# One VectorE operation per score tile, weights loaded within the last batch, and written-out blocks, in an attention and mixture-of-experts kernel

## The edit

A score tile's 512 columns go through one VectorE instruction: its second operand is an access pattern of two pieces of 256 columns, the tile's window and a run of zeros (`FAR_ZEROS`) at the end of the arena, so that the maximum covers near and far columns, and `mrest` and its join go. The expert weights are laid out expert by expert and loaded as the windows of each step of the last batch come free; the gathered rows lie beyond the windows, and the order of rows and the first four gathers move into the last batch's steps. The loops over blocks and tiles (`rounds`) are written out on every engine.

```diff
@@ -102,6 +102,7 @@
         win_flat = arena[:]
         win = arena[:, 0:NQ * HI * EPITCH].rearrange("p (a n c) -> p a n c", a=NQ, n=HI)
 
+        FAR_ZEROS = ARENA - EPITCH
         kept = sb("kept", [P, NB, TB, D], F32)
         kept_flat = kept[:].rearrange("p b j d -> p (b j d)")
         opsq_n, opsk_n = NQ * QH * L // 2, NQ * QH * L
@@ -138,9 +139,8 @@
         relx = sb("relx", [HD, NREL], F32)
         relp = sb("relp", [HD, 3, NREL], BF16)
         rel_ops = sb("rel_ops", [KROWS, NREL], BF16)
-        dump = sb("dump", [P, 2, 2 * P], BF16)
+        dump = sb("dump", [P, 2, L], BF16)
         mwin = sb("mwin", [P, HI], F32)
-        mrest = sb("mrest", [P, HI], F32)
         mhigh = sb("mhigh", [P, HI], BF16)
         mparts = sb("mparts", [P, 2 * HI], F32)
         mrow = sb("mrow", [2 * HI, P], BF16)
@@ -202,18 +202,23 @@
 
 
         at = 0
-        wgu, at = carve(win_flat, at, (KT, NE + 1, 2 * FFN_I))
+        wgu, at = carve(win_flat, at, (NE + 1, KT, 2 * FFN_I))
+        wgu_end = at
+        wgu = wgu.rearrange("p e k i -> p k e i")
         wdn, at = carve(win_flat, at, (NE + 1, D))
-        xs, at = carve(win_flat, at, (XS, D))
         xsT, at = carve(win_flat, at, (2, KT, P))
         egate, at = carve(win_flat, at, (2, FFN_I))
         hid, at = carve(win_flat, at, (2, FFN_I))
         hidT, at = carve(win_flat, at, (2, P))
         ysb, at = carve(win_flat, at, (XS, D))
+        cout, at = carve(win_flat, at, (XS, D))
+
+        WINDOW = HI * EPITCH
+        assert at <= NQ * WINDOW
+        xs, at = carve(win_flat, NQ * WINDOW, (XS, D))
         cy2, at = carve(win_flat, at, (XS, D))
-        cout, at = carve(win_flat, at, (XS, D))
         cs, at = carve(win_flat, at, (LS, D))
-        assert at <= ARENA
+        assert at <= FAR_ZEROS
         cy1 = xs
         o2T_flat = o2T[:].rearrange("p k l -> p (k l)")
         cf, at = carve(o2T_flat, 0, (2, D))
@@ -318,15 +323,9 @@
         def rounds(eng, total, emit, size=XS):
 
             assert total % size == 0 and total >= size
-            for u in range(size):
-                emit(u, u, 0)
-            if total > 2 * size:
-                with eng.Fori(1, total // size - 1) as i:
-                    for u in range(size):
-                        emit(size * i + u, u, i)
-            if total > size:
+            for i in range(total // size):
                 for u in range(size):
-                    emit(total - size + u, u, total // size - 1)
+                    emit(size * i + u, u, i)
 
 
 
...
@@ -506,6 +499,27 @@
                         wait(sp, S(f"win{s.p1q}_{half}"), 48 * (s.p1b + 1) if s.p1 else 0)
                         sp.dma_start(bias_d[s.p0q % 2, hs].rearrange("h p c -> p h c")[:, :, 0:NREL],
                                      bias_sb[:, half]).then_inc(S(f"bias_out{half}"), 16)
+                if s.last and s.qd >= 1 or s.after and s.qd == 0:
+                    load_weights(s)
+
+            def load_weights(s):
+
+                q = s.G - 1 - NQ * (NB - 1)
+                sp.wait_ge(S("st_done"), 16 * s.G)
+                sp.wait_ge(S("max_done"), HI * s.G)
+                w = S("mlp_in")
+
+                def mine(end):
+                    return q * WINDOW < end <= (q + 1) * WINDOW
+
+                for e in range(NE + 1):
+                    if mine((e + 1) * KT * 2 * FFN_I):
+                        for side, src in ((0, swg if e == NE else ewg[e]), (1, swu if e == NE else ewu[e])):
+                            sp.dma_start(wgu[:, :, e, side * FFN_I:(side + 1) * FFN_I],
+                                         src.rearrange("(k p) i -> p k i", p=P)).then_inc(w, 16)
+                for e in range(NE + 1):
+                    if mine(wgu_end + (e + 1) * D):
+                        sp.dma_start(wdn[:, e], swd if e == NE else ewd[e]).then_inc(w, 16)
 
             def rows_stored():
                 for u in range(2):
@@ -518,39 +532,26 @@
             bodies(sp, emit, {1: rows_stored, 3: tables_used})
 
 
-            sp.wait_ge(S("st_done"), 16 * NQ * NB)
-            sp.wait_ge(S("max_done"), HI * NQ * NB)
-            w = S("mlp_in")
-            for e in range(NE):
-                for side, src in ((0, ewg), (1, ewu)):
-                    sp.dma_start(wgu[:, :, e, side * FFN_I:(side + 1) * FFN_I],
-                                 src[e].rearrange("(k p) i -> p k i", p=P)).then_inc(w, 16)
-                sp.dma_start(wdn[:, e], ewd[e]).then_inc(w, 16)
-            for side, src in ((0, swg), (1, swu)):
-                sp.dma_start(wgu[:, :, NE, side * FFN_I:(side + 1) * FFN_I],
-                             src.rearrange("(k p) i -> p k i", p=P)).then_inc(w, 16)
-            sp.dma_start(wdn[:, NE], swd).then_inc(w, 16)
-
-            for k in range(2):
-                sp.wait_ge(S(f"s_out{k}"), 16 * NT // 2)
             sp.wait_ge(S("exp_done"), 16 * NQ * NB)
             sp.wait_ge(S("pv_done"), TB * NQ * NB)
 
             def load_tile(n, u):
                 sp.dma_start(cs[:, u], s_d[rows_of(n)]).then_inc(S(f"tile_in{u}"), 16)
 
-            for n in range(LS):
-                load_tile(n, n)
-
             def store_y(n, slot, i):
                 u = slot % XS
-                if slot == 0 and not isinstance(n, int):
+                if n == LS:
+                    for k in range(2):
+                        sp.wait_ge(S(f"s_out{k}"), 16 * NT // 2)
+                    for m in range(LS):
+                        load_tile(m, m)
+                if slot == 0 and 1 <= i <= NB:
                     sp.dma_start(kept[:, bass.ds(i - 1, 1)].rearrange("p b j d -> p (b j) d"), x_rows[i - 1]).then_inc(S("x_kept"), 16)
                 sp.wait_ge(S("y_ev"), n + 1)
                 alone(sp)
                 sp.dma_start(eout_d[rows_of(n)], ysb[:, u]).then_inc(S(f"y_out{u}"), 16)
 
-            assert NBLK // (2 * XS) - 2 == NB
+            assert NBLK // (2 * XS) - 2 == NB and LS == 2 * XS
             rounds(sp, NBLK, store_y, 2 * XS)
 
             def store_tile(n, slot, i):
@@ -647,47 +648,58 @@
                         if c == 2 and s.p1:
                             store_maxima(s)
                         split_low(s, c)
-                spread_rows(s)
+                if not s.last:
+                    spread_rows(s)
                 if s.oproj:
                     store_attention(s, (2, 3))
                 if s.p1 and not s.proj:
                     store_maxima(s)
                 if s.oproj:
                     store_attention(s, (4, 5))
-
-            def spread_rows(s):
-                if (isinstance(s.b, int) and s.b < 0) or s.after:
-                    return
-                if isinstance(s.b, int) and s.b == 0 and s.qd < 2:
-                    return
-                tiles = range(s.G - 2 + min(s.qd, 2), s.G - 1 + min(s.qd + 1, 2)) if s.last else [s.G - 2]
-                for t in tiles:
-                    u, n = (t % 2, t // 2) if isinstance(t, int) else (s.qd % 2, 2 * s.b + s.qd // 2 - 1)
-                    scatter(t, u, n)
-
-            def scatter_ready():
-                pool.wait_ge(S("routed"), 1)
-                pool.wait_ge(S("order_zeroed"), 16)
-
-            assert NT == NQ * NB
-            bodies(pool, emit, {3: scatter_ready})
-
-
-            for k in range(4):
-                pool.wait_ge(S(f"scatter{k // 2}_{k % 2}"), 16 * NT // 2)
-            pool.dma_start(order[:], order_d.rearrange("(p b) c -> p (b c)", p=P)).then_inc(S("order_in"), 16)
-            pool.wait_ge(S("order_in"), 16)
-            for u in range(2):
-                pool.wait_ge(S(f"xn_out{u}"), 16 * NB // 2)
-            pool.wait_ge(S("st_done"), 16 * NQ * NB)
-            pool.wait_ge(S("max_done"), HI * NQ * NB)
-            for n in range(NBLK):
+                if s.last:
+                    spread_rows(s)
+                if s.last and s.qd == 2:
+                    load_order()
+                if s.last and s.qd == 3:
+                    pool.wait_ge(S("order_in"), 16)
+                    for n in range(XS):
+                        gather_rows(n)
+
+            def load_order():
+                for k in range(4):
+                    pool.wait_ge(S(f"scatter{k // 2}_{k % 2}"), 16 * NT // 2)
+                pool.dma_start(order[:], order_d.rearrange("(p b) c -> p (b c)", p=P)).then_inc(S("order_in"), 16)
+
+            def gather_rows(n):
                 u = n % XS
                 if n >= XS:
                     pool.wait_ge(S(f"xs_in{u}"), 16 * (n // XS))
                     pool.wait_ge(S("xs_turned"), n - XS + 1)
                 g.indirect_dma_start(xs[:, u], None, xn_d,
                                      bass.IndirectOffsetOnAxis(ap=order[:, n:n + 1], axis=0)).then_inc(S(f"xs_in{u}"), 16)
+
+            def spread_rows(s):
+                if s.b < 0 or s.after or s.last and s.qd >= 2:
+                    return
+                if s.b == 0 and s.qd < 2:
+                    return
```

(54 more changed lines are left out.)

## The computation

```python
# x: (16, 512, 256); 16 heads of 16; K = 64; 16 experts, two chosen for each token
xn = layernorm(x)
# attention with relative positions
q, k, v = split(xn @ in_proj_weight.T + in_proj_bias); q = q / sqrt(16)
scores = einsum('bhid,bhjd->bhij', q, k)
rel    = clip(pos[None, :] - pos[:, None], -64, 64) + 64
bias   = take_along_axis(einsum('bhid,rd->bhir', q, rel_pe), rel, axis=-1)
s = (softmax(scores + bias) @ v).heads_together() @ out_w.T + out_b
# mixture of experts
top2, idx = top_k(sigmoid(xn @ gate_w + gate_b), 2); top2 /= sum(top2)
mlp(x, wg, wu, wd) = (silu(x @ wg) * (x @ wu)) @ wd        # inner width 128
f = xn + mlp(xn, shared) + sum_k top2[k] * mlp(xn, expert[idx[k]])
out = x + s * silu(f)
```

## Where the time went without the edit

| what | value |
|---|---|
| time, median of 3 | 2189.39 us (2186.61 to 2191.99) |
| profiled execution: own time, span | 2195.46 us, 2193.7 us |
| busy share: PE, VectorE, ScalarE, GpSimd | 84%, 73%, 41%, 33% |
| attention, 1500 to 1590 us: PE, VectorE busy; clock; DMA share | 84.67 of 90, 75.34 of 90 us; 1.00; 0.89 |
| chain of waits, 300 to 1690 us: lines 1379, 1378 (maxima) | 6.2%, 3.7% of 1390 us |
| the same: line 775 (scores), DMA of `mrow` | 13.5%, 9.5% |
| line 1464, joining the two maxima, time on the chain | 0.19 us (982.75 to the next step of the chain) |
| line 1378, one execution; line 1379, one execution | 421 ns, 415 ns; each x1024 |
| last exponentials end; last attention work of PE before the experts | 1693.5 us; products, turning back and output projection after it |
| expert blocks | 1724 to 2016 us |
| combining | 2016 us to the end |
| chain, 2020 to 2192 us: DMA of expert rows, GpSimd gathers, issue | 37.1%, 23.5%, 20.7% |

### Profiler output for the unedited kernel

One profiled execution on the slowest core, in us unless ns is written; L12 is line 12 of the kernel. 1 busy time (PEld: TensorE's weight loads), 2 busy tenths in 40 slices (PEclk: granted clock), 3 DMA queues, 4 the chain that ended last, 5 costly groups with the idle time before them and its releaser, 6 DMA issues.

```text
span 2193.7 us, 46361 instructions
## 1 busy us (share of the span) xinstructions
PE 1850.4 (84%) x13796; PEld 1176.0 (54%) x13797; DVE 1598.2 (73%) x5890; ACT 909.2 (41%) x1958; POOL 719.7 (33%) x1043
## 2 busy tenths in 40 slices
PE   4517899999999999998999989899998588888765
PEld 2303555555555555555555555555555466666554
DVE  6887888788887888887788888788874233333777
ACT  2202444444444444444444444444445233333333
POOL 2201222223222233222223322222332444443776
PEclk8657999999999999999999999899999799999999
DMA  9948899888988988897898988789881655556887
GB/s 312 333 111 214 223 245 234 235 234 232 243 232 226 247 235 248 226 241 208 221 246 241 244 227 232 207 231 251 232 218 39 211 153 166 165 152 158 240 253 217
DMA packets 504263, 481.72 MB, mean 220 GB/s; under 512 B 42146, under 2 KB 473586, under 8 KB 504066
## 3 DMA queue, kind: packets, MB, share of 16 engines
q1 hardware_dynamic: 447938, 408.02, 67.7%
q0 software_dynamic: 28448, 44.76, 7.9%
q10 hardware_dynamic: 27680, 26.52, 3.9%
HBM read 278.64 MB, written 199.89 MB: 218 GB/s over the span
## 4 chain that ended last, share of the span: by engine, by line
PE 48%; DVE 20%; DMA 12%; issue 12%; POOL 6%; SPq 1%; ACT 1%; DVEq 0%; POOLq 0%; ACTq 0%
PE bank L775 9%; PE bank L747 7%; PE bank L801 7%; DMA kept<-mrow 7%; PE bank L951 6%; DVE dump L1379 5%; PE bank L751 4%; PE bank L962 3%; DMA arena<-expert_out,idx 3%; DVE mrest L1378 3%; PE bank L824 2%; DVE columns L1400 2%; DVE bias_sb L1391 2%; PE bank L943 2%; PE bank L750 2%
## 5 line engine op out<-in xcount | busy, mean ns | idle before, releaser
L1114 ACT ACTIVATE kept<-bank 128x512 f32<-128x512 f32 x1024 | 607.1, 597 | 809.2 <-PE bank L751 797.4
L1378 DVE TENSOR_REDUCE mrest<-bank 128x1 f32<-128x256 f32 x1024 | 431.0, 421 | 193.2 <-PE bank L775 130.7
L1379 DVE CUSTOM_DVE_ANT_0 dump<-bank,arena 128x256 bf16<-128x256 f32 x1024 | 424.8, 415 | 0.0
L775 PE MATMUL bank<-kept 96*128 96x128 bf16 (+4 forms) x3072 | 372.7, 264 | 12.5 <-DVE mwin L1379 11.8
L747 PE MATMUL bank<-ident,arena 128*128 128x128 f32 x1536 | 354.0, 285 | 0.9 <-ACT kept L1114 0.9
L1391 DVE SCALAR_TENSOR_TENSOR bias_sb<-tri,bank 128x129 f32<-128x129 f32 x1024 | 286.1, 348 | 60.1 <-PE bank L790 58.9
L603 POOL TENSOR_TENSOR parts<-columns,parts 128x512 bf16<-128x512 f32 x96 | 111.5, 1162 | 628.5 <-DVE parts L1402 628.2
L747 PEld LDWEIGHTS bank<-ident,arena 128*128 128x128 f32 x1536 | 193.5, 142 | 205.4 <-issue 110.5
L775 PEld LDWEIGHTS bank<-kept 96*128 96x128 bf16 (+1 forms) x3072 | 196.8, 102 | 180.0 <-issue 116.4
L750 PE MATMUL bank<-kept 98*128 98x64 bf16 (+3 forms) x1024 | 282.2, 276 | 0.0
L751 PE MATMUL bank<-kept 98*128 98x448 bf16 (+3 forms) x1024 | 281.8, 275 | 0.0
(11 more groups left out here) (148 smaller groups left out, 2662.5 us busy)
## 6 DMA issues: line engine op xcount, KB each, us to landing
arena<-bias_rows SPq DMA_DIRECT2D x128, 768.0 KB, 9.1
kept<-qk_parts SPq DMA_DIRECT2D x192, 384.0 KB, 7.7
bias_rows<-bias_sb SPq DMA_DIRECT2D x128, 516.0 KB
qk_parts<-parts SPq DMA_DIRECT2D x96, 384.0 KB
qk_parts<-parts SPq DMA_DIRECT2D x96, 256.0 KB
expert_out<-arena SPq DMA_DIRECT2D x144, 128.0 KB
arena<-bias_rows SPq DMA_DIRECT2D x256, 64.0 KB, 8.8
qk_parts<-parts SPq DMA_DIRECT2D x96, 128.0 KB
```

The costliest lines, as they stand in the source:

```text
L775: mm = pe.matmul(bank[to, c0:c0 + m], q[:, h, rows], k[:, X, h, j0:j0 + m], start=True, stop=True)
L1114: a.activation(probs[:, J % 2, h], ST[un % 2][:, :], ACT.Exp).then_inc(S("exp_done"), 1)
L1378: v.tensor_reduce(mrest[:, un:un + 1], FB[un % 3][:, EPITCH:L], AX.X, ALU.max)
L1379: v.tensor_tensor_reduce(dump[:, un % 2, 0:EPITCH], FB[un % 3][:, 0:EPITCH], win[:, s.p1q, window_at(un), 0:EPITCH], 1.0, -3.4028234663852 ...
```

## Timing with the edit

New time over old: 0.9698, so faster.

The changed kernel takes 2122.45 us (median; 2117.29 to 2127.99) against 2188.18 us for the kernel before: ratio 0.9698, 95% interval 0.9663 to 0.9733, or 65.7 us less. The two profiled executions, 2193.7 and 2126.3 us long, differ by 67.4 us, and can be cut at the same events; in time they stand above the medians, at 2195.46 and 2127.99 us.

| stretch | before | after | difference | forecast |
|---|---|---|---|---|
| ahead of attention | 191.7 | 191.6 | -0.1 | 0 |
| attention | 1501.2 | 1474.5 | -26.7 | -25 |
| gap | 31.0 | 9.4 | -21.6 | -22 |
| experts | 291.5 | 273.4 | -18.1 | -21 |
| combining | 178.3 | 177.4 | -0.9 | -4 |

A forecast was written before the change was run, and what follows sets the result against it. The prediction took PE and VectorE to bound attention, PE the experts, and GpSimd's gathers and transfers combining. Savings of 25 + 22 + 21 + 4 = 72 us gave about 2117 us, 2088 to 2150 for eight in ten.

The forecast's parts named there:

- the join of the maxima: Attention: joining the two maxima, 0.19 us, leaves the path to the row maxima 64 times, 12 us.
- the written-out rounds: Expert stage, bound by PE: 16 or so boundaries written out save 1.3 us each, 21 us.
- the combining stage: Last stage: still waits for GpSimd's gathers and their transfers; 4 us given for its loops.
- The length of the new instruction: VectorE in attention: one 512-column maximum takes 0.61 us against 0.68 us for the pair, 70 us less work.
- The strongest counter-case: Attention: the instruction takes 0.80 us, VectorE bounds every step, 120 us given back, 2235 us; slower given 0.04.
- shorter maxima: Attention: maxima hold 137 us of the chain of waits; a tenth of that saved, 14 us.
- The gain in attention: Attention stage: shorter maxima and the missing join together make about 25 us.
- PE takes the rest as its limit: Attention: of 70 us less VectorE work, PE as limit leaves about 25 us of gain, merge included.
- The gap: Between last scores and expert blocks: earlier weight loads and gathers let blocks begin near 1702 instead of 1724, 22 us.

## Afterwards

### Why the prediction came out as it did

The forecast was 2117 us (2088 to 2150), and 2122.45 us was measured. The direction and the three places of the gain were right. Of the terms, the join of the maxima, the written-out rounds and the combining stage were mis-sized, and two waits were missed, one of which happened to offset an error: that the total came within 6 us is in part luck.

The main cause of the gain is that the change shortened the path at three places: VectorE's maxima in attention, the wait for the expert weights, and PE's stops at the loops' boundaries. In the traces before and after, attention fell by 26.7 us, the gap ahead of the expert blocks by 21.6 us and the experts' stage by 18.1 us, of 67.4 us in all. Each was shown by putting one part back: the two-instruction maximum with its join costs 17.6 us, late weights 14.5 us, the loops 33.6 us. The last is more than the written-out form had brought, as PE stood longer at the loops' boundaries than in the kernel before, in part at a lower granted clock (0.95 over the stage); that the three add up to the whole difference is chance.

**The length of the new instruction: right.** The forecast took 0.61 us from start to start over 512 columns, from a subtraction of that size with SBUF operands; measured, 0.61 us, against 0.68 us for the pair. The strongest counter-case, 0.80 us because the two-part pattern would not stream, did not occur (its 2235 us also kept the 14 us of shorter maxima, which a longer instruction would not have brought; without them it comes to about 2254 us). The trace is near it with an instruction that also takes a maximum: 687 ns for 512 columns and 415 ns for the 256 of the window. In the traces the two halves last 0.42 us each and the one instruction 0.69 us, 0.15 us less than their sum; but each instruction overlaps its neighbour by 0.08 us, so from start to start the saving is 0.07 us.

**The gain in attention: the place right, the size less sure.** The forecast was 25 us, 12 of them from the join of the two maxima and 14 from shorter maxima. The join alone, put back, cost 6.3 us by medians, with overlapping intervals, though it lengthened the way from the last maximum to the cast by 0.21 us at each of 64 steps, 13 us in all. So counting it in full at every step is the term that was most likely too large; the times do not shut out 12 us. Both parts together cost 17.6 us when put back, so about 11 us belong to the shorter maxima. The 26.7 us between the two traces is more; with the same attention code three runs spread over 14.4 us in that stretch, so the 9 us between the two figures are not assigned to anything.

**PE takes the rest as its limit: right, as far as was tried.** With the far half of the maximum left out, VectorE lost another 221 us of work from 300 to 1600 us; its waits for PE rose from 149.6 to 349.1 us, and the kernel gained only 14.8 us. So VectorE is the limit no more. PE, busy for 94.7% of the stretch, is the likely one; no run made PE's work shorter to show it.

**The gap: right in size, not all of it kept.** 22 us were forecast and 21.6 us seen. Loading the weights late again lengthened the gap by 19.7 us but shortened the experts' stage by 4.2 us, in the main since in the changed kernel PE arrives ahead of its first gathers and idles 2.22 us for one; and the kernel lost 14.5 us. The forecast assumed that whatever PE starts earlier stays gained.

**The written-out rounds: mis-sized, and a wait missed.** The forecast compared a loop boundary with a written-out boundary over five blocks and took 1.3 us. Over whole rounds of eight, 16.24 us became 14.60 us (means of 16 rounds before and of 14 after the stall): 1.64 us each, 26 us over 16 boundaries. Over the five blocks that the forecast compared, the means are 10.94 and 9.55 us, so 1.4 us; its 9.82 us was a single crossing, and it gave the round's other three blocks nothing, where 0.2 us was. The forecast missed that in writing out SyncE's part the eight loads of attention rows went between the eighth and the ninth block's store: 4.89 us of issues ahead of the next store, four result buffers full, VectorE idle for 5.01 us, and then PE at a granted clock of 0.50 from 1710.3 to 1717.0 us. With these loads moved to the front, two rounds took 28.9 us instead of 36.0, and the clock did not fall. So 26 us less 7 us of stall less about 1.3 us in the first round (17.4 us against 16.1, with the wait for gathered rows in it) make the 18.1 us measured. The forecast's 21 us was near it by two errors of opposite sign. The Trainium skill's "Perfetto Trace Analysis", section "DMA Optimizations", says that it may make sense to give loads one issuing engine and stores another, above all with loops. Here both share SyncE, and the traces show 7 us for a burst of loads ahead of stores; no run tried two engines.

**Combining: 4 us forecast, 0.9 us found.** Its chain still goes over GpSimd's 128 gathers (1.26 us from start to start) and their transfers of 3 to 4 us, and putting the loops back made it only 1.4 us longer. The loops there cost nothing to speak of.

### What to carry to other kernels

Cost an instruction from start to start among its neighbours, and merge two where the fixed part that is not hidden, here 0.07 us, recurs a thousand times on an engine that still holds others up; check first how far the next engine is from its limit, for of the 85 us that VectorE was spared here at most 26.7 us reached the time. Judge a loop boundary over whole rounds, not over a few steps. And when a loop is written out or loads are moved, read the order in each DMA-issuing queue anew: eight loads ahead of one store cost 7 us here because only four buffers stood behind them.

### What was not expected of the hardware

- Reading the accumulator after a maximum (0.08 us) takes no time of the engine's own: the next instruction starts in the same 0.01 us.
- With the loops back, PE idled 0.89 to 0.98 us ahead of one matmul group and 0.95 to 1.03 us behind it at each boundary from 1719.51 us on but the last. Six of these boundaries were followed by matmuls at half speed (0.85 us for a pair that else takes 0.43), and the granted clock from 1700 to 1960 us was 0.95; behind the others, with idle times as long, it stayed up. The kernel before, with at most 0.91 us of idle at each such place, kept 1.00 from 1730 to 2016 us. What picks the boundary was not tried.
- The same attention code took 1461.1, 1472.7, 1474.5 and 1475.5 us in four profiled executions. What sets this was not tried.
